# Cross-attention and mixture-of-experts layers on one core: half 0 three expert pairs ahead, the double norm in closed form, slots and picks in fewer vector operations

**Trace summary.** One profiled execution on the slowest core, in us unless ns is written; L12 is line 12 of the kernel. 1 busy time (PEld: TensorE's weight loads), 2 busy tenths in 40 slices (PEclk: granted clock), 3 DMA queues, 4 the chain that ended last, 5 costly groups with the idle time before them and its releaser, 6 DMA issues.

```text
span 295.5 us, 3874 instructions
## 1 busy us (share of the span) xinstructions
PE 249.6 (84%) x1234; PEld 170.4 (58%) x1234; DVE 188.6 (64%) x499; ACT 129.4 (44%) x251; POOL 78.6 (27%) x99
## 2 busy tenths in 40 slices
PE   0696899989988285889999869976999999999993
PEld 0363545544545121447868737835588888888872
DVE  2574434535347988768624254677588888888883
ACT  2435336565642260113334225835255555555552
POOL 2473023370013270000044011020023453544500
PEclk9957689999999979799999997999599999999999
DMA  7970000000000000000003000000002122121001
GB/s 239 425 293 0 0 2 0 1 0 2 1 0 2 0 0 1 2 0 0 2 1 107 3 1 0 2 0 0 0 0 75 39 68 71 36 71 36 0 0 71
DMA packets 4433, 11.47 MB, mean 39 GB/s; under 512 B 761, under 2 KB 1081, under 8 KB 4162
## 3 DMA queue, kind: packets, MB, share of 16 engines
q1 hardware_dynamic: 4114, 10.46, 10.6%
q10 hardware_dynamic: 304, 0.82, 0.8%
HBM read 10.75 MB, written 0.52 MB: 38 GB/s over the span
## 4 chain that ended last, share of the span: by engine, by line
PE 62%; DVE 20%; issue 6%; POOL 5%; ACT 3%; DMA 2%; ACTq 0%; DVEq 0%; POOLq 0%
PE bank L1447 5%; PE bank L1449 5%; PE bank L1448 5%; PE bank L1011 4%; PE bank L1077 4%; DVE att L574 3%; PE bank L1455 3%; DVE arena_b L630 3%; PE bank L1486 3%; PE bank L1121 3%; PE bank L1489 3%; PE bank L1487 3%; DVE smax L472 2%; PE bank L1350 2%; POOL arena_a L313 2%
## 5 line engine op out<-in xcount | busy, mean ns | idle before, releaser
L973 ACT ACTIVATE arena_d<-bank,bias 128x512 f32<-128x512 f32 x34 | 23.4, 689 | 36.1 <-PE bank L1449 36.0
L743 DVE SCALAR_TENSOR_TENSOR arena_d<-bank,bias,arena_d 128x512 f32<-128x512 f32 x34 | 25.5, 751 | 14.0 <-PE bank L1455 14.0
L472 DVE TENSOR_REDUCE smax<-bank 128x8 f32<-128x1232 f32 x16 | 22.9, 1440 | 17.8 <-PE bank L1077 17.8
L859 ACT ACTIVATE arena_c<-bank 128x512 f32<-128x512 f32 x40 | 23.0, 598 | 25.0 <-PE bank L1108 24.9
L376 POOL CAST arena_b<-rec 128x512 fp32r<-128x512 f32 x17 | 16.8, 985 | 52.3 <-PE bank L1489 42.4
L289 POOL TENSOR_TENSOR rstd<-vareps,neghalf 128x4 f32<-128x4 f32 x10 | 10.6, 1059 | 71.9 <-DVE vareps L435 71.7
L1447 PE MATMUL bank<-arena_b 128*128 128x512 f32 x68 | 27.3, 401 | 0.0
L1449 PE MATMUL bank<-arena_b 128*128 128x512 f32 x68 | 27.0, 396 | 0.0
L1448 PE MATMUL bank<-arena_b 128*128 128x512 f32 x68 | 26.9, 396 | 0.0
L1017 PE MATMUL bank<-pack,onesb 128*128 128x512 bf16 x92 | 25.9, 416 | 0.0
L752 DVE TENSOR_TENSOR arena_b<-arena_d,arena_b 128x512 fp32r<-128x512 f32 x34 | 23.2, 681 | 0.7 <-ACT arena_b L979 0.7
(11 more groups left out here) (243 smaller groups left out, 514.1 us busy)
## 6 DMA issues: line engine op xcount, KB each, us to landing
rec<-in_rec SPq DMA_DIRECT2D x17, 257.0 KB, 2.6
arena_d<-in_fc SPq DMA_DIRECT2D x1, 2048.0 KB, 10.4
fc<-in_fc SPq DMA_DIRECT2D x1, 2048.0 KB, 14.8
x<-in_x SPq DMA_DIRECT2D x2, 256.0 KB, 5.6
out<-x SPq DMA_DIRECT2D x2, 256.0 KB, 2.0
pack<-in_pack ACTq DMA_DIRECT2D x1, 452.0 KB, 4.7
watt<-in_watt SPq DMA_DIRECT2D x1, 384.0 KB, 6.3
ctx<-in_ctx ACTq DMA_DIRECT2D x1, 308.0 KB, 6.5
```

Of the source, the lines that this page charges most:

```text
L472: dve.tensor_reduce(smax[:, n, :].rearrange("p (q h) -> p q h", q=2), heads(flat[:, c0:c0 + NBLK * P]), AX.X, ALU.max).then_inc(Z["max_don ...
L743: dve.scalar_tensor_tensor(gu[:, c, :], bank[:, 2 + c, :], bias[:, u, 1:2], sil[:, c, :], ALU.add, ALU.mult).then_inc(Z["gu_ready"], 1)
L859: act.activation(pT[:, n % RING, :], bank[:, 3 + n % 2, :], ACT.Exp, scale=float(DH) ** -0.5)\
L973: act.activation(sil[:, c, :], bank[:, c, :], ACT.Silu, bias=bias[:, u, 0:1]).then_inc(Z["sil_ready"], 1)
```

**Starting point.**

- median of 3 runs: 298.24 us (295.36 to 299.6)
- profiled execution: 297.29 us, span 295.5 us, granted clock 0.941
- busy: PE 84%, DVE 64%, PEld 58%, ACT 44%, POOL 27%
- chain that ended last: PE 62%, DVE 20%, issue 6%, POOL 5%, ACT 3%, DMA 2%
- one step of the pair loop, VectorE: L743 751 ns, L752 681 ns, L748 680 ns
- 100 to 118 us (threshold search): PE 10.69 us busy, DVE 15.56, clock 0.91
- 195 to 215 us (into the pair loop): PE 16.66 us busy, DVE 12.66, clock 0.83
- 235 to 285 us (pair loop): PE 50.00 us busy, DVE 42.36, ACT 28.43, POOL 21.55, clock 1.00

**Computes.**

```python
x = x + xattn0(layernorm(x), ctx)     # 16 heads, 154 context rows
x = x + ffn0(layernorm(x))            # 8 experts, each takes its 128 best rows
x = x + xattn1(layernorm(x), ctx, mask)
x = x + ffn1(layernorm(x))            # 32 experts, each row takes 8, and a shared expert

# ffn0, xf: 1024 x 128
scores = softmax(xf @ gate_w.T); vals, idx = top_k(scores.T, 128)
y = layernorm(xf[idx]) * ln_w + ln_b              # a second norm of normed rows
out = gelu(y @ fc1 + b1) @ fc2 + b2
xf = xf.at[idx].add(out * vals)

# ffn1
aff = sigmoid(x @ Wr + br); w = top 8 of 32 of aff, divided by their sum
gate = silu(x @ Wg[e] + bg[e]); up = x @ Wu[e] + bu[e]
y = shared(x) + sum_e w[:, e] * ((gate * up) @ Wd[e] + bd[e])
```

**Change tried.** The second norm of the first expert layer is computed from the mean and variance of the first (variance times 1 + eps, plus eps squared) instead of measuring the normed rows; GpSimd makes the scales and ScalarE applies them, to the sum for the residual too. The slot numbers come out of four vector operations instead of nine, with the sums done in the prefix matmuls, and a pick of four experts is one comparison of 512 columns with both operands broadcast, instead of four of 128. The first gathered expert's columns are copied out apart. In the second cross attention the halves go one after the other, and most of TensorE's idle matmuls there are gone. In the last layer half 0 goes three pairs ahead of half 1; the shared expert skips the router's weights; the first two steps use sigmoid and a multiplication for silu; the loops are written out; splits have five buffers instead of three.

```diff
-LOOPS = PAIRS // 3
+SPLITS = 5
+SIGMOIDS = 2
+STEPS = [(u, 0) for u in range(3)]
+for _u in range(PAIRS):
+    STEPS.append((_u, 1))
+    if _u + 3 < PAIRS:
+        STEPS.append((_u + 3, 0))
+NSTEP = len(STEPS)
+LAST = {b: max(k for k in range(NSTEP) if STEPS[k][1] == b) for b in range(B)}
...
-            pool.wait_ge(L["mask"], 16)
-            rsqrt()
-            rsqrt()
+            for b in range(B):
+                rsqrt()
+                pool.wait_ge(Z["twice_var"], b + 1)
+                pool.tensor_tensor(rtwice[:, b], vtwice[:, b], neghalf[:, :], ALU.pow).then_inc(Z["twice_ready"], 1)
+                pool.wait_ge(Z["twice_ready"], 2 * b + 1)
+                pool.tensor_tensor(shtwice[:, b], negmean[:, b], rtwice[:, b], ALU.mult).then_inc(Z["twice_ready"], 1)
+                pool.wait_ge(Z["rstd_ready"], 3 + b)
+                pool.tensor_tensor(shift[:, b], negmean[:, b], rstd[:, b], ALU.mult).then_inc(Z["shift_ready"], 1)
+                pool.tensor_tensor(rplus[:, b], onesrow[:, 0:TB], rstd[:, b], ALU.add).then_inc(Z["shift_ready"], 1)
             pool.wait_ge(Z["pv_done"], len(ROUNDS) * COMBOS)
             pool.memset(slotT[:, :].bitcast(F32), 0.0).then_inc(Z["cleared"], 1)
-            rsqrt()
-            rsqrt(shifts=True)
-            pool.wait_ge(Z["y0_ready"], 2 * TB)
-            pool.tensor_tensor(res[:, :, :], x1[:, :, :], y0[:, :, :], ALU.add).then_inc(Z["res_ready"], 1)
...
+                if twice:
+
+                    dve.tensor_scalar(vtwice[:, h], mv[:, h, :, 1], 1.0 + EPS, EPS * EPS, ALU.mult, ALU.add)\
+                        .then_inc(Z["twice_var"], 1)
...
-            aggregate(n)
-            dve.wait_ge(Z["y0_ready"], TB)
-            norm(y0, xn, 0, "yh_ready")
+            aggregate(n, twice=True)
             gate_shift(1, n)
             gate_scores(1)
-            center(n, x1, y0, TB, "y0_ready")
-            dve.wait_ge(Z["y0_ready"], T)
-            measure(y0, TB)
-            dve.wait_ge(L["mask"], 16)
-            dve.tensor_scalar(keep[:, :, :], mask[:, :, :], 0.0, None, ALU.is_equal).then_inc(Z["keep_ready"], 1)
...
-            dve.wait_ge(Z["pre_psum"], 1)
-            dve.tensor_copy(pre[:, :, :, :].rearrange("p k t e -> p (k t e)"), bank[:, 6, 0:2 * T * E0])
-            link(dve.tensor_scalar(room[:, :], bank[:, 7, 0:E0], -1.0, float(CAP), ALU.mult, ALU.add))
-            rb = room[:, None, :].broadcast_to([P, T, E0])
-            link(dve.tensor_tensor(work[:, 0], pre[:, 1], rb, ALU.is_lt))
-            link(dve.tensor_tensor(work[:, 1], work[:, 0], gteq[:, 1], ALU.mult))
-            link(dve.tensor_tensor(work[:, 0], work[:, 1], gteq[:, 0], ALU.add))
-            link(dve.tensor_tensor(work[:, 2], pre[:, 1], rb, ALU.min))
-            link(dve.tensor_tensor(work[:, 1], work[:, 2], pre[:, 0], ALU.add))
-            link(dve.scalar_tensor_tensor(work[:, 2], work[:, 1], -NOSLOT, work[:, 0], ALU.add, ALU.mult))
-            dve.tensor_scalar_add(slot[:, :, :], work[:, 2], NOSLOT).then_inc(Z["slot_ready"], 1)
+            dve.wait_ge(Z["pre_psum"], 2)
+            upto = bank[:, 6, 0:T * E0].rearrange("p (t e) -> p t e", t=T)
+            link(dve.scalar_tensor_tensor(work[:, 0], upto, float(CAP), gteq[:, 1], ALU.is_lt, ALU.mult))
+            link(dve.tensor_tensor(work[:, 1], work[:, 0], gteq[:, 0], ALU.add))
+            dve.wait_ge(Z["pre_ready"], 1)
+            link(dve.scalar_tensor_tensor(work[:, 2], upto, float(CAP), pre[:, :, :], ALU.min, ALU.add))
+            dve.scalar_tensor_tensor(slot[:, :, :], work[:, 2], -NOSLOT, work[:, 1], ALU.add, ALU.mult)\
+                .then_inc(Z["slot_ready"], 1)
             dve.wait_ge(Z["slot_ready"], 1)
 
             def picks(g, t):
 
                 n = E0 // 2
-                for e in range(g * n, (g + 1) * n):
-                    ins = dve.tensor_scalar(pick[:, t, e, :], const("iota"), slot[:, t, e:e + 1], None, ALU.is_equal)
-                ins.then_inc(Z["pick_ready"], 1)
+                dve.tensor_tensor(pick[:, t, g * n:(g + 1) * n, :], const("iota")[:, None, :].broadcast_to([P, n, P]),
+                                  slot[:, t, g * n:(g + 1) * n, None].broadcast_to([P, n, P]), ALU.is_equal)\
+                    .then_inc(Z["pick_ready"], 1)
...
+            def gated(k):
+
+                u, b = STEPS[k]
                 dve.wait_ge(Z["sil_ready"], k + 1)
-                dve.wait_ge(Z["upw_psum"], k + 1)
-                dve.scalar_tensor_tensor(gu[:, c, :], bank[:, 2 + c, :], bias[:, u, 1:2], sil[:, c, :],
-                                         ALU.add, ALU.mult).then_inc(Z["gu_ready"], 1)
-                if not first:
-                    low_hidden(k - 1, 1 - c)
-                dve.wait_ge(Z["gu_ready"], k + 1)
-                dve.tensor_tensor(hh[:, c, :], gu[:, c, :], bank[:, 4 + c, :], ALU.mult).then_inc(Z["hh_ready"], 1)
-
-            def low_hidden(k, c):
+                if k < SIGMOIDS:
+                    link(dve.scalar_tensor_tensor(sil[:, k % 2, :], bank[:, k % 2, :], bias[:, u % SPLITS, 0:1],
+                                                  sil[:, k % 2, :], ALU.add, ALU.mult))
+                dve.wait_ge(Z["up_psum"], k + 1)
+                to = gu if u else hh
+                dve.scalar_tensor_tensor(to[:, k % 2, :], bank[:, 2 + k % 2, :], bias[:, u % SPLITS, 1:2], sil[:, k % 2, :],
+                                         ALU.add, ALU.mult).then_inc(Z["gu_ready" if u else "hh_ready"], 1)
+
+            def weighted(k):
+
+                if STEPS[k][0]:
+                    n = sum(u > 0 for u, _ in STEPS[:k + 1])
+                    dve.wait_ge(Z["upw_psum"], n)
+                    dve.wait_ge(Z["gu_ready"], n)
+                    dve.tensor_tensor(hh[:, k % 2, :], gu[:, k % 2, :], bank[:, 5 - k % 2, :], ALU.mult)\
+                        .then_inc(Z["hh_ready"], 1)
+
+            def low_hidden(k):
                 dve.wait_ge(Z["hhi_ready"], k + 1)
-                dve.tensor_tensor(hlo[:, c, :], hh[:, c, :], f32(hhi[:, c, :]), ALU.subtract)\
+                dve.tensor_tensor(hlo[:, k % 2, :], hh[:, k % 2, :], f32(hhi[:, k % 2, :]), ALU.subtract)\
                     .then_inc(Z["hlo_ready"], 1)
 
...
+            low_input(0)
+            center(n[1], x3, y0, TB, "y3_ready")
+            router(0)
+            gated(0)
+            low_input(1)
+            low_weights(0)
+            gated(1)
+            low_hidden(0)
+            weighted(1)
+            for k in range(2, NSTEP):
+                gated(k)
+                low_hidden(k - 1)
+                weighted(k)
+                if k == 2:
+                    router(1)
+                if k == 4:
+                    low_weights(1)
+            low_hidden(NSTEP - 1)
...
+                center(x1, xn, b * TB, b, "yh_ready", rtwice, shtwice)
...
+                center(x1, res, b * TB, b, "res_ready", rplus, shift)
...
-                act.activation(ygT[:, cs], bank[:, 0, :], ACT.Identity, bias=const("ln_b"), scale=const("ln_w"))\
-                    .then_inc(Z["ygT_ready"], 1)
+                for c0, c1 in ((0, P), (P, S)):
+                    act.activation(ygT[:, g * S + c0:g * S + c1], bank[:, 0, c0:c1], ACT.Identity, bias=const("ln_b"),
+                                   scale=const("ln_w")).then_inc(Z["ygT_ready"], 1)
...
+            exponents(0, 0, TB)
+            exponents(1, 0, 1)
+            turned_exponents(0)
+            exponents(1, 1, TB)
+            turned_exponents(1)
...
+            def silu(k):
+
+                if k >= 2:
+                    act.wait_ge(Z["hh_ready"], k - 1)
                 act.wait_ge(Z["gate_psum"], k + 1)
-                act.activation(sil[:, c, :], bank[:, c, :], ACT.Silu, bias=bias[:, u, 0:1]).then_inc(Z["sil_ready"], 1)
-
-            def high_hidden(k, c, free=True):
+                f = ACT.Silu if k >= SIGMOIDS else ACT.Sigmoid
+                act.activation(sil[:, k % 2, :], bank[:, k % 2, :], f, bias=bias[:, STEPS[k][0] % SPLITS, 0:1])\
+                    .then_inc(Z["sil_ready"], 1)
...
+            router_input(0)
+            affinities(0)
+            silu(0)
+            router_input(1)
+            affinities(1)
+            silu(1)
+            high_weights(0)
+            high_hidden(0)
+            for k in range(2, NSTEP):
+                silu(k)
+                high_hidden(k - 1)
+                if k == 4:
+                    high_weights(1)
+            result(0)
+            high_hidden(NSTEP - 1)
+            result(1)
...
-                    if i < TB - 1:
-                        idle_work(1, 2)
...
-            idle_work(6, 5)
...
-                    idle_work(12, 5)
...
+            def gate_and_up(k):
+
+                u, b = STEPS[k]
+                r = u % SPLITS
+                if b == 0:
+                    pe.wait_ge(Z["split_ready"], u + 1)
+                if k >= 2:
+                    pe.wait_ge(Z["hh_ready"], k - 1)
+                if u == 0:
```

(231 more changed lines are left out.)

144 lines of the change are left out of this document (51 added, 93 removed).

**Predicted.** VectorE was taken to set the end in front of the expert loop, TensorE inside it. Savings of 2.5 + 2 + 6.5 = 11 us took 298.2 to 287 us, range 281.5 to 292.5.

**Outcome.** Faster: a run takes 4.0% less time than it did.

The changed kernel took 288.20 us (median of 4 runs, 285.19 to 289.56), the kernel before 298.26 us in the runs beside them: 10.1 us less, ratio 0.9603 with a 95% interval of 0.9473 to 0.9733. The forecast was 287 us.

The account below looks back on a forecast made before the run.

Parts of the forecast that it names:

- The router norm: Before the threshold search: the closed form moves VectorE's work to GpSimd and ScalarE, saving 2.5 us.
- Slots and picks: Before the first experts: wider comparisons save 0.9 us, five fewer small operations 0.8, the split copy 0.4; together about 2.
- The last layer: Expert loop entry: half 0 starts early, step 4 comes some 8 us earlier; less the half clock's part, 6.5 us.
- The steady loop: Pair loop: the steady step stays at ten matmuls, so at 2.29 us, and the tail keeps its length.
- The forecast's way to a slower kernel: Pair loop: GpSimd's splits or a low clock add 0.4 us to each of 34 steps, about 301 us; chance 0.03.

**Why the prediction was right, and which terms were off.**

The forecast of 287 us met 288.2, and the direction was right. That the sum fits so well is in part luck: its terms for the stretch in front of the first expert layer were too small, its largest term, 6.5 of 11 us for the last layer, was too large, and the two nearly cancel.

**The main cause.** VectorE's chain in front of the first expert layer got shorter. The kernel before with only the new norm, slots and picks (the front) took 293.25 us against 298.31; with only the new cross attention and pair loop (the back) it took 294.51. So the front gives 5.1 us by itself and 6.3 on top of the back (294.5 to 288.2); the back gives 3.8 by itself and 5.1 on top of the front. The traces show the front's share at its place. From the last output copy of the first attention, ahead of the new norm, to the first expert's product, the kernel before takes 44.60 us (86.56 to 131.16) and the changed one 38.72 (86.34 to 125.06): 5.9 us. With the front alone it is 38.73, with the back alone 44.51.

**The router norm, forecast at 2.5 us, gave 3.7.** The search starts at 98.04 instead of 101.99, and 0.22 of these 3.95 us were there before the norm began. VectorE no longer centres and measures twice and converts the mask ahead of the search. The forecast counted little more than the second half's part, from 98.67 to 101.99, and hardly any of the first half's second measuring and centring. These were on the path too: without them the copy that spreads the second half's scores starts at 95.24 instead of 98.24. The norm could have given more: that copy took 1.44 us instead of 0.43, as told in the last section.

**Slots and picks, forecast at 2 us, gave 2.15**, the forecast size along another path. VectorE saved more than forecast: the eight comparisons take 684 ns each, as read from the subtraction of the same width, but overlap, and so took 4.91 us instead of 6.37, where 5.4 was forecast. Part of that was lost. Behind the search the chain now runs through TensorE: idle matmuls (products whose result nobody reads, put in to keep TensorE at work) for 2.33 us until 119.32, the turning of the slot numbers for 1.46, then the gather. VectorE has the slot numbers ready at 117.97 and the last comparison at 122.92, 1.6 us ahead of the gather's end, so a still faster pick would give little. Moving these idle matmuls was not tried.

**The last layer, forecast at 6.5 us, is the term that was mis-sized.** By the medians, cross attention and loop alone gave 3.8 us; in the profiled executions 1.14 were won on the way through the cross attention and 0.15 on the entry into the loop. The forecast said that half 0 would leave the cross attention some 3 us earlier and that step 4 would come some 8 us earlier, and it took 1.5 us off for the clock. Four things stand in its place.

- Half 0 does not leave the cross attention earlier. From the sum after the first expert layer to half 0's first turned tile the new order takes 22.32 us at full clock, and 23.83 in the kernel with the new cross attention and loop alone, where the clock was 0.79 from 175 to 180 us. The old order takes 21.97 at full clock, in the kernel with the new front alone, and 23.46 in the kernel before, where the clock was 0.68 from 177 to 182. So the 1.14 us are the clock's and not the order's.
- The clock cost more than was taken off. With most idle matmuls gone, TensorE had gaps (busy 1.27 of 2 us from 189 to 191), and from 193 to 201 us the granted clock was 0.50, the 1.2 GHz level, while it worked on the gates of the first steps. With idle matmuls back in the gaps the clock stayed at 1.00, step 5's router weights came 3.85 us earlier, and the time was 285.64 us. The Trainium skill, TensorE: Matmul & The Clock Gate, section "Part 1: The HAM clock gate (the "warmup" mystery)", says that the throttled state is the default and that activity releases it; by that rule filling the gaps keeps the clock, and the trace agrees (1.00 against 0.50 in the same stretch). The old entry was not free of it: in the kernel before the clock fell between 205 and 207 us, where TensorE was busy for 0.08 us, and was 0.50 to 0.52 until 213.
- The head start works, but it pays back what the new order costs. With the halves taking turns as before, and all else changed, the kernel took 295.31 us, 7.1 more. There TensorE waits, with no work from 205 to 207 us, for the second router on VectorE, which runs behind step 2's products; the half clock follows. From half 0's first turned tile to step 5 that order takes 30.3 us, the old kernel 25.87 and the changed one 25.72. Starting half 0's pairs early hides the second router, and so the entry comes out even with the old one.
- Even at the full clock the entry takes 22.1 us. TensorE there waits for VectorE and ScalarE, as the forecast had it for the first steps.

Three things stay open. How much of the 7.1 us is the wait for the router and how much the half clock that follows it was not separated. No run holds the old entry at full clock, so what the new entry gives at an equal clock is not known; with the new front alone the old entry took 29.95 us, with the clock low for longer. And the 3.8 us that cross attention and loop give by the medians are not to be found in the one profiled execution, which was among the longest of its kernel.

**The steady loop.** The forecast's way to a slower kernel, a step longer by 0.4 us, did not happen: steps follow at 2.3 us as before, and from step 5 to the end it is 72.9 us against 73.0.

**What to carry to other kernels.**

Read the gain of an early start from the moment at which the steady rhythm begins, not from the moment at which the first work starts: between the two lie the clock and the other engines. Work taken from the engine that is alone on the path (here VectorE around a serial search) came through nearly in full, 5.9 us in the traces and 5.1 by the medians, while a reordering of an entry that several engines share can cost as much as its best part gains. Before crediting a stage with a gain, compare the granted clock there in both traces: here 1.14 us were the clock's. Before idle matmuls are dropped to get them out of the way, look at which gaps they filled: put back in the gaps, they kept the clock at 1.00 and the entry became 3.6 us shorter.

**What the runs showed of the hardware.**

A VectorE copy took three times as long beside a fill by GpSimd. The copy that spreads the second half's scores took 0.43 us in the kernel before and in the one with cross attention and loop alone, and 1.43 to 1.45 in all four kernels with the new norm, where GpSimd reaches a fill of 1,232 columns at that moment. The timeline of the changed kernel:

```profile
94.81 0.53 POOL L364 MEMSET arena_c<- 128x512 f32 x1
95.27 1.12 POOL L365 MEMSET arena_c<- 128x1232 f32 x1
```

```profile
95.24 1.43 DVE L528 COPY arena_c<-sc 128x512 f32<-128x512 f32 x1
```

The copy ends some 0.3 us behind the fill. The Trainium skill, SBUF — State Buffer, section "🔬 SBUF: two separate sides", says that VectorE in a two-port mode and GpSimd share a pair of ports under an exclusive lock, and that whoever comes second waits; the trace fits, with 1.0 us lost on the chain. GpSimd was at its first fill when the copy began. The fill was not moved to try it, and the trace does not show the copy's mode, so the lock as the cause is argued and not shown.

Executions of one kernel differ by as much as a part of the change: with the front alone, 286.48 to 294.43 us in ten runs. The profiled one, at 293.78, lost 4 us of its lead on the way into the loop, where the clock was at half. The shortest had the highest mean clock, 0.969 against 0.935 to 0.964 in the others, but the clock's mean does not explain all: at 0.940 one execution took 290.68 us and another 293.86.
